# Graph network on one core: VectorE widens the sort's digits, GpSimd scatters four lots of edges from on-chip places, two later stages scatter one lot less

**Profile.** The page is one execution under the profiler, slowest core; times in us unless marked ns, Lnnn a source line. Parts: engine busy times, 40 slices in busy tenths (PEclk is TensorE's granted clock), DMA queues, the critical chain, the costliest instruction groups (busy, mean ns, idle before and its releaser), DMA issues. The chain is left out here.

```text
span 4948.3 us, 67711 instructions
## 1 busy us (share of the span) xinstructions
PE 2718.4 (55%) x18118; PEld 2300.7 (46%) x18119; DVE 3532.2 (71%) x6301; ACT 1738.0 (35%) x5084; POOL 3368.7 (68%) x3350
## 2 busy tenths in 40 slices
PE   5566596455555553569544654655534555546543
PEld 1344496344454453446433554545533445545542
DVE  6565554477777775464576888888885888888887
ACT  0166400011111111000004657556551556566562
POOL 4577674777777775666547777777745777777771
PEclk7666698566666666769766665665655665656655
DMA  4800299577777775500022222222202222222210
GB/s 48 153 1 1 69 158 222 166 219 219 219 219 218 220 209 174 134 4 2 6 44 63 53 50 48 54 54 47 47 12 68 54 54 49 49 54 53 49 35 16
DMA packets 481749, 447.01 MB, mean 90 GB/s; under 512 B 124138, under 2 KB 428589, under 8 KB 481084
## 3 DMA queue, kind: packets, MB, share of 16 engines
q1 hardware_dynamic: 226634, 202.26, 16.3%
q0 software_dynamic: 116768, 136.51, 12.7%
q10 hardware_dynamic: 138066, 104.78, 8.7%
HBM read 306.94 MB, written 136.34 MB: 90 GB/s over the span
## 5 line engine op out<-in xcount | busy, mean ns | idle before, releaser
L2428 POOL DMA_INDIRECT tg<-tab_d,tail_ids x1632 | 1676.0, 1027 | 531.7 <-issue 493.4
L2483 PE MATMUL acc<-pr,sum_hot 128*96 128x65 f32 x3264 | 547.0, 366 | 728.8 <-ACT pr L2564 580.3
L1597 POOL DMA_INDIRECT xg<-tab_d,src_i x784 | 767.9, 979 | 246.0 <-issue 237.9
L2483 PEld LDWEIGHTS acc<-pr,sum_hot 128*96 128x96 f32 x3264 | 529.4, 279 | 747.5 <-issue 747.5
L2474 PE MATMUL hr<-near_table,near_hot 128*128 x4896 | 665.0, 300 | 322.3 <-ACT pr L2537 265.8
L2474 PEld LDWEIGHTS hr<-near_table,near_hot 128*128 128x128 f16 x4896 | 551.5, 118 | 434.6 <-issue 351.1
L478 POOL DMA_INDIRECT sorted_edges_d<-place_batch x336 | 342.6, 1020 | 199.2 <-DMA place_batch<-place_queue_d 99.8
L2537 ACT ACTIVATE pr<-hr 128x495 f32<-128x495 f32 x576 | 316.9, 558 | 434.7 <-PE hr L2474 433.1
L2550 ACT ACTIVATE tg<-tg,coef_b 128x64 f32<-128x64 f32 x1632 | 398.7, 337 | 2.6 <-DVEq L2982 2.6
L1611 PE MATMUL hq<-ex,sameU 128*128 128x128 f32 x1568 | 271.7, 353 | 214.9 <-DVEq L1715 182.9
L1611 PEld LDWEIGHTS hq<-ex,sameU 128*128 128x128 f32 x1568 | 264.5, 267 | 229.9 <-issue 229.9
(11 more groups left out here) (520 smaller groups left out, 5760.7 us busy)
## 6 DMA issues: line engine op xcount, KB each, us to landing
spread_d<-zeros ACTq DMA_DIRECT2D x56, 896.0 KB
ex<-spread_d SPq DMA_DIRECT2D x112, 448.0 KB, 5.7
msg_d<-back ACTq DMA_DIRECT2D x112, 448.0 KB
near_hot<-head_row_d SPq DMA_DIRECT2D x96, 408.0 KB
tg<-tab_d,tail_ids POOLq DMA_INDIRECT x1632, 2.5
idsU<-dst_short_d SPq DMA_DIRECT2D x112, 224.0 KB, 6.5
pairs_d<-pair_m SPq DMA_DIRECT2D x3, 4800.0 KB
pair_m<-pairs_d SPq DMA_DIRECT2D x3, 4800.0 KB, 19.9
```

Of the source, the lines that this page charges most:

```text
L1597: l.eng.indirect_dma_start(xg[j.c % ROWS][:, half * H + k, :], None, K.tab1, bass.IndirectOffsetOnAxis(ap=src_i[:, t:t + 1], axis=0)).then ...
L2428: e.indirect_dma_start(tg[:, u % TAILS * GQ + k, :], None, K.tab3, bass.IndirectOffsetOnAxis(ap=K.tail_ids[:, u * GQ + k:u * GQ + k + 1], ...
L2483: ins = e.matmul(sums[:, bass.ds(at[k], D + 1)], sum_hot[u % 2][:, k, :], pr[s][:, t.start + k, 0:D + 1], start=False, stop=False, skip_gr ...
```

**Timings so far.**

| engine | busy us | share of the span |
|---|---|---|
| TensorE (PE) | 2718.4 | 55% |
| VectorE (DVE) | 3532.2 | 71% |
| ScalarE (ACT) | 1738.0 | 35% |
| GpSimd (POOL) | 3368.7 | 68% |

**Reference program.**

```python
edge_index = jnp.stack([src, dst])           # 100,000 edges, 3,125 nodes, D = 64, sorted by dst
x = _layernorm(x + _L0_gnn_ref(x, edge_index, 4))            # four normalised sums over edges
x = _layernorm(x + _L1_gnn_ref(x, src, dst, ...))            # gated messages, sum and max by dst
x = _layernorm(x + _L2_gnn_ref(x, edge_index, ...))          # three convolutions with a skip path
x = _layernorm(x + _L3_gnn_ref(x, rel, edge_index, edge_type_33))

def _L3_gnn_ref(e, rel, edge_index, edge_type):              # twice:
    head, tail = edge_index
    res = ...                                                # hyperbolic function of e[head], e[tail], rel[type]
    sums = jnp.zeros(...).at[head].add(res)                  # and the mean by head
```

**Modification.** In the sort the widening moves from GpSimd to VectorE, in a layout with pairs of columns innermost. The places are made integers after every four steps, not once at the end. GpSimd scatters lots 0 and 1 in the sort itself, and lots 2 and 3 in the step tables, both with places and codes that are still on chip; lot 4 follows there through the queue. The build and the hops keep their 20 and 12 lots, the first convolution's product has 3 lots in place of 4, the last product 4 in place of 5, the others as many as before.

```diff
-HELD = (3, 32)
+HELD = (5, 32)
-HOP_LOTS = (23, 12)
+HOP_LOTS = (25, 12)
+SORT_LOTS, DIRECT = 2, 4
...
-        eye, weigh = sb("digit_eye", [TWIN, SB], F16), sb("digit_weight", [TWIN, P], F16)
+        eye, weigh = sb("digit_eye", [TWIN, SB, 2], F16), sb("digit_weight", [TWIN, P], F16)
...
+            v.tensor_copy(K.next_code[:, :], code[:, SORT_LOTS * BATCH:DIRECT * BATCH]).then_inc(l.sem, l.add(1))
             v.sem_inc(coded, 1)
...
-            with l.loop(STEPS // SLOTS) as i:
+            def widen(s, n):
+                v.tensor_tensor(spread[s][:, :, :].rearrange("p b (k two) -> p b k two", two=2),
+                                digits[:, bass.ds(n, G)].rearrange("p (k two) -> p k two", two=2).unsqueeze(1).to_broadcast([TWIN, SB, G // 2, 2]),
+                                eye[:, :, :].unsqueeze(2).to_broadcast([TWIN, SB, G // 2, 2]), ALU.mult).then_inc(spread_made, 1)
+
+            def turned(first):
+                at = bass.ds(first, SLOTS * G)
+                v.tensor_scalar(place_i[:, at], place[:, at], -OWN, None, ALU.add).then_inc(placed, 1)
+            v.wait_ge(offset, 2)
+            for s in range(SLOTS):
+                widen(s, s * G)
+            with l.loop(STEPS // SLOTS - 1) as i:
                 for s in range(SLOTS):
                     v.wait_ge(ranked, i * SLOTS + (s + 1))
                     choose(s, i * (SLOTS * G) + s * G)
+                    widen(s, i * (SLOTS * G) + (s + SLOTS) * G)
+                v.wait_ge(picked, i * SLOTS + SLOTS)
+                turned(i * (SLOTS * G))
...
             v.wait_ge(picked, STEPS)
-            v.tensor_scalar(place_i[:, :], place[:, :], -OWN, None, ALU.add).then_inc(picked, 1)
+            turned((STEPS - SLOTS) * G)
...
-            e.wait_ge(offset, 2)
+            e.wait_ge(coded, 1)
             e.sem_inc(l.sink, 1)
-
-            def widen(s, n):
-                e.tensor_tensor(spread[s][:, :, :], digits[:, bass.ds(n, G)].unsqueeze(1).to_broadcast([TWIN, SB, G]),
-                                eye[:, :].unsqueeze(2).to_broadcast([TWIN, SB, G]), ALU.mult).then_inc(spread_made, 1)
...
+            e.wait_ge(placed, 1)
+            e.sem_inc(l.sink, 1)
+            for n in range(SORT_LOTS):
+                place_direct(l, K, n, code[:, n * BATCH:(n + 1) * BATCH])
...
+def place_direct(l, K, n, codes):
+
+    for k in range(BATCH):
+        at = n * BATCH + k
+        l.eng.indirect_dma_start(K.sorted_edges[:, :], bass.IndirectOffsetOnAxis(ap=K.place_i[:, at:at + 1], axis=0),
+                                 codes[:, k:k + 1], None).then_inc(K.sent[n % 2], 16)
...
-            place_batches(l, K, 0, 3)
+            for n in range(SORT_LOTS, DIRECT):
+                place_direct(l, K, n, K.next_code[:, (n - SORT_LOTS) * BATCH:(n - SORT_LOTS + 1) * BATCH])
+            place_batches(l, K, DIRECT, 1)
...
-            queue_batches(l, K, 0, 3)
+            queue_batches(l, K, DIRECT, 1)
...
-        conv(x, B2[:, :, R], B1[:, :, L], narrow, (37, 4), beside_first)
+        conv(x, B2[:, :, R], B1[:, :, L], narrow, (39, 3), beside_first)
...
-            A.product(scaled(B2[:, :, L], B2[:, :, R]), apart, B2[:, :, R], narrow, gathered, (51, 5))
+            A.product(scaled(B2[:, :, L], B2[:, :, R]), apart, B2[:, :, R], narrow, gathered, (52, 4))
```

More of the change, by code:

```diff
@@ L318, in sort_places @@
         pp = [st.enter_context(nc.psum_tensor(fresh(f"placeps{s}"), [P, 512], F32)) for s in range(SLOTS)]
-        cleared, loaded, marked, hots, counted, summed, based, offset, spread_made, ranked, picked, coded, stored = (
-            sem(n) for n in ("cleared", "loaded", "marked", "hots", "counted", "summed", "based", "offset", "spread_made", "ranked", "picked", "coded", "stored"))
+        cleared, loaded, marked, hots, counted, summed, based, offset, spread_made, ranked, picked, coded, stored, placed = (
+            sem(n) for n in ("cleared", "loaded", "marked", "hots", "counted", "summed", "based", "offset", "spread_made", "ranked", "picked", "coded", "stored", "placed"))
         half = T // 2
@@ L333, in sync @@
             e.dma_start(K.dst_keep.rearrange("(p j) -> p j", p=P), keep[:, :]).then_inc(K.sorted_out, 16)
-            e.wait_ge(picked, STEPS + 1)
+            e.wait_ge(placed, STEPS // SLOTS)
             e.dma_start(K.queue[:, :, 0, :].rearrange("n p k -> p n k"), place_i[:, :].rearrange("p (n k) -> p n k", k=BATCH)).then_inc(K.sorted_out, 16)
@@ L350, in vector @@
             v.memset(digits[:, :], 0.0).then_inc(l.sem, l.add(1))
-            v.tensor_tensor(eye[:, :], K.ident[0:TWIN, 0:SB], K.ident[0:TWIN, TWIN - SB:TWIN], ALU.add).then_inc(l.sem, l.add(1))
+            for two in range(2):
+                v.tensor_tensor(eye[:, :, two], K.ident[0:TWIN, 0:SB], K.ident[0:TWIN, TWIN - SB:TWIN], ALU.add).then_inc(l.sem, l.add(1))
             v.tensor_copy(code[:, :], K.src_col[:, :]).then_inc(l.sem, l.add(1))
@@ L388, in vector @@
                     choose(s, i * (SLOTS * G) + s * G)
+                    widen(s, i * (SLOTS * G) + (s + SLOTS) * G)
+                v.wait_ge(picked, i * SLOTS + SLOTS)
+                turned(i * (SLOTS * G))
+            for s in range(SLOTS):
+                v.wait_ge(ranked, STEPS - SLOTS + s + 1)
+                choose(s, (STEPS - SLOTS + s) * G)
             v.wait_ge(picked, STEPS)
-            v.tensor_scalar(place_i[:, :], place[:, :], -OWN, None, ALU.add).then_inc(picked, 1)
+            turned((STEPS - SLOTS) * G)
             v.wait_ge(loaded, 48)
@@ L457, in loads_until @@
 def loads_until(n):
-    return sum(1 for m in range(n % 2, n + 1, 2) if not HELD[0] <= m < HELD[0] + HELD[1])
+    return sum(1 for m in range(n % 2, n + 1, 2) if m >= DIRECT and not HELD[0] <= m < HELD[0] + HELD[1])
 def place_batches(l, K, first, count, pace=None, stored=BATCH, held=None, ahead=0):
@@ L544, in keep_early @@
     K.place_i = tables.enter_context(nc.sbuf_tensor(fresh("place_i"), [P, T], I32, side="right"))
+    K.next_code = tables.enter_context(nc.sbuf_tensor(fresh("next_code"), [P, (DIRECT - SORT_LOTS) * BATCH], I32, side="right"))
     K.same_node = tables.enter_context(nc.sbuf_tensor(fresh("same_node"), [P, T], BF16, side="right"))
@@ L1870, in gpsimd @@
         def gpsimd(l):
-            place_batches(l, K, 35, 2)
+            place_batches(l, K, 37, 2)
         def sync(l):
-            queue_batches(l, K, 35, 2)
+            queue_batches(l, K, 37, 2)
             pairs.load(l, LOADS // 2, LOADS)
@@ L1974, in vector @@
                 v.wait_ge(l.sem, l.done())
-            dense(nc, K, [first, beside], room, vector, batches=(41, 2))
-        conv(B1, B2, B2, broad, (43, 6), beside_second)
+            dense(nc, K, [first, beside], room, vector, batches=(42, 2))
+        conv(B1, B2, B2, broad, (44, 6), beside_second)
         with ExitStack() as late:
@@ L1997, in vector @@
                         drained(l, d, F + m, B2[:, :, L])
-                dense(nc, K, [first, beside, second], room, vector, batches=(49, 2))
+                dense(nc, K, [first, beside, second], room, vector, batches=(50, 2))
             def gathered(l, b, c):
```

**Effect.** Faster: a run takes 0.67% less time than it did.

The changed kernel takes 4916.95 us (4913.5 to 4923.64), against 4950.51 us for the kernel before in the same measurements: a ratio of 0.9933, 95% interval 0.992 to 0.9945, or 34 us less. The profiled execution took 4913.5 us, its span is 4911.7 us, 36.6 us less than before.

The account below looks back on a forecast made before the run. GpSimd was taken to bound the sort loop and, by its scatters, the ends of three later stages; 3 - 12 - 11.4 - 17.7 = -38 us gave 4914 us, range 4898 to 4933 us.

Parts of the forecast that it names:

- The sort, forecast to cost 3 us: Sort loop: VectorE does widening and reduction, 0.95 to 1.0 us a step against 0.92; with 28 scatters draining, 3 us added.
- The way to a slower kernel: Sort: VectorE's f16 widening holds up 28 scatters, 3.1 us each; sort ends some 50 us late, 4962 us; slower, chance 0.03.
- The step tables and the build, forecast together at 12 us saved: GpSimd ends step tables near 182 us, VectorE at 200.9 us sets the end; some returns in build; 12 us saved.
- The first convolution, forecast at 11.4 us: First convolution's product: 14 scatters fewer, 17.7 us; VectorE's end at 2121.95 us then bounds it, so 11.4 us saved.
- The last product, forecast at 17.7 us: Last product: GpSimd ends 21 us behind VectorE, so the whole lot removed counts, 17.7 us saved.

**Why the sum came out and one of its steps did not.**

The main cause of the 34 us: two later stages, which GpSimd's scatters ended, each have one lot of 14 scatters less. The last product became 17.70 us shorter and the first convolution's product 10.24 us, 28 of the 36.6 us by which the profiled span shrank. With the sort untouched and only the later stages' lots as in the change, the same two stages were 19 and 11 us shorter; but the step tables, which had to take the two lots, grew by 32 us, and the kernel got 6 us slower. With the front of the change alone, and the later stages as before, it got 17 us faster. So the widening on VectorE has its worth in the room that it gives GpSimd in front.

**The sort, forecast to cost 3 us with 0.95 to 1.0 us a step: the pace right, the cost 0.55 us.** A step takes 0.98 us against 0.92 us before, because a widening of 391 ns now stands in line with the reduction of 633 ns. Most of that comes back at the ends of the loop: the first reduction starts at 62.37 us instead of 62.78 us, the last four steps have no widening between them (2.27 us for the four), and the last conversion takes 0.19 us instead of 0.57 us. The Trainium skill, "VectorE: DVE Perf Modes", section "The perf-mode tier table", gives `tensor_tensor` on bf16 values in SBUF twice the rate of fp32; no run here widens in fp32, so that factor is not shown.

**The way to a slower kernel, scatters held up by VectorE's widening: did not come.** The 28 scatters beside it took 1013 ns on average, against 958 ns undisturbed, and had ended at 103.5 us, 15 us before the next stage; GpSimd's DRAIN behind them, the instruction that each engine has last before the barrier, ended at 110.8 us. "GPSIMD Engine Reference" of the Trainium skill, section "Key points", has GpSimd share its SBUF interfaces with VectorE, in contention with instructions of two SBUF inputs; here that can account for at most those 6%.

**The step tables and the build, forecast together at 12 us saved: 3.6 us, the step that failed.** The forecast took VectorE as what ends the step tables once GpSimd is done early; that would end the stage 16 us sooner, of which 4 us were to return in the build. ScalarE's clears had no term in it. The step tables became 11.58 us shorter and the build 7.94 us longer.

In the step tables GpSimd's last scatter was early, at 185.2 us instead of 203.3 us, and VectorE was done at 198.4 us, but ScalarE, which clears a table through 20 DMAs there, could not issue the last of them until 205.9 us, 18 us later than before (187.7 us). The 15 us behind GpSimd's last scatter had not shrunk either: its DRAIN ended 14.0 us behind the scatter, where before it was 13.8 us, so it came even 0.5 us behind VectorE's (199.2 us against 198.7 us).

ScalarE was late because of the scatters' place in time. Before, they began only at 143 us, when their lots had come back from the queue; now they begin at 123 us and run beside the clears almost from the start. With 14 scatters instead of 42 in that stage and the later stages as before, the same issue took 62.7 us instead of 87.1 us, the stage 79.4 us instead of 88.4 us, and VectorE ended it. From 166 to 186 us the DMA engines moved 156 GB/s in the changed kernel, with 15 scatters in the stretch, and 405 GB/s in that other one, with none. That both streams share the engines agrees with the Trainium skill, "DMA: Bandwidth & Descriptors", section "SWDGE vs HWDGE vs iDMA", by which the two kinds of queue sit side by side in each DMA engine and take turns; the turns themselves no run here shows.

The rest of the loss is in the build. The forecast said that "some of that returns in the build, where GpSimd has little slack": right in kind, too small in size. The clears still running at 207 us held the one transfer with the build's 20 lots (280 KB) for 9.9 us instead of 4.0 us, and GpSimd's first scatter came 10.7 us into the stage instead of 4.8 us. Its 280 scatters then took 5 us longer from first to last, nearly all of it in one wait of 6.88 us before the 113th, which was 1.71 us before. Before, ScalarE had ended that stage, 1.6 us behind GpSimd's DRAIN; now GpSimd ended it, 6.2 us behind ScalarE's.

Moving 6 of the 20 clears into the sort brought the build's lots in 3.6 us, the build to 369.8 us, the step tables to 82.9 us and the whole kernel to 48 us less than before instead of 34 us. So the clears are shown as the cause of the late end of the step tables and of the build's late start. The one long wait in the build is not shown to be theirs: it was still 5.12 us with those clears moved, and no view names what ended it.

**The first convolution, forecast at 11.4 us through VectorE's end: right**, at 10.24 us. GpSimd's last scatter ends at 2105.2 us, VectorE at 2115.85 us, and the next stage begins 1.8 us behind VectorE, where before it was 6.3 us behind GpSimd. **The last product, forecast at 17.7 us: 17.70 us**, as GpSimd still ends it.

Not foreseen were 5.6 us in the stages that the forecast left out. The largest part is the last part of the messages, 2.16 us shorter, where GpSimd's DRAIN ended 11.0 us behind its last scatter instead of 13.8 us. That is not put down to the change: with the lots of that stage and behind it as before it took 49.8 us, against 53.25 us in the profile of the kernel before.

The forecast sum of 38 us came near the measured 34 us (36.6 us in the profiled spans) partly by luck. The two later stages, 28 us, came as argued; but 8.4 us missing in the step tables and the build were mostly made up by these 5.6 us and by a sort that cost 2.4 us less than allowed.

**What to carry to other kernels.**

When an engine hands off its work early, look at everything that shares the stage's DMA engines, not only at the compute engines that are next to end it: here ScalarE, with no compute at all in that stage, ended it by issuing clears. A small scatter cost GpSimd 0.96 us here, but beside large transfers the DMA engines moved 156 GB/s instead of 405 GB/s; so try such scatters where no large transfer runs, or move the transfer, as with the 6 clears. The length of each stage from first instruction to first instruction of the next, listed for both kernels, finds such a loss even where the total comes out near the forecast, and the DRAIN that ends last names the engine.

**What the hardware showed that was not expected.**

- Clears of 896 KB each: ScalarE needed 62.7 us to issue 20 of them with 14 scatters in the stage, 69.5 us with 42 that began 25 us later than the clears, 87.1 us with 42 that began 4 us later.
- Where GpSimd ended a stage, the next began well behind its last scatter: 5.8 us in the build of the changed kernel, 6.3 us in the first convolution's product before, 6.9 us in the step tables when only the later lots were changed, 11 to 12 us in the last product in every kernel, 14.9 us in the step tables before, with clears running. Where VectorE or ScalarE ended a stage, it was 1.3 to 1.8 us. The trace shows what GpSimd does in that time: its DRAIN, which ended 13.8 us behind the last scatter in the step tables before and 10.0 us behind it in the last product.
- What the DRAIN waits for is not shown. In the last product of the kernel before the DMA engines moved nothing from 2455 to 2464 us, while GpSimd's DRAIN ran on to 2464.0 us.
